# A GNN attention layer and expert FFN on eight cores: mask bound 2, a copy of v, two mask loads, the residual and an addition moved, and the last output transfer issued by ScalarE

## The chip, the cores and the metric

The kernel runs on the 8 cores of one Trainium2 chip, one batch element of x on each core, with no exchange between the cores. The metric is the device time in microseconds (us) of the slowest core. The engines of a core are TensorE (PE, with its weight loads as PEld), VectorE (DVE), ScalarE (ACT), GpSimd (POOL) and SyncE (SP), which here only issues transfers.

## The reference

For x of 8 x 1024 x 128 and an integer mask adj of 1024 x 1024 it computes two residual layers:

```python
x = x + gnn(layernorm(x), adj)
x = x + ffn(layernorm(x))

# gnn: q, k, v = x @ W.T + b in 4 heads of 32; keys in 8 chunks of 128
scores = clip(q @ k.T / sqrt(32), -10, 10); scores = where(adj == 0, -10, scores)
attn = softmax(scores, over the 128 keys of each chunk)
ctx = sum over the chunks of attn @ v
out = layernorm(ctx @ Wo.T + bo + x) * gamma + beta

# ffn: 8 experts, the best 2 of each token weighted by a softmax of their gate logits
h = relu(x @ W1[e] + b1[e]); y = h @ W2[e] + b2[e]; out = sum over e of combine[e] * y
```

## The kernel before

**Work and order.** Each core handles its 1024 tokens as two query chunks of 512 (`QC`). A step g = 0 to 15 (`G`) is one pair of query chunk (g // 8) and key chunk (g % 8). Each engine has a program written out by hand, and the engines meet only through semaphores. Whatever stands first in an engine's program and waits holds up all that is behind it.

**One step g.** TensorE makes the scores of four heads, two at a time (`scores(g, pair)`, L522), into two PSUM buffers. VectorE clips a pair (`clip`, L944): the upper limit is a constant and the lower one is the `bound` tile, made from adj so that a masked entry is forced to the value of -10. ScalarE takes the exponential (`exp`, L757). Two steps later (`LAG_PV`) TensorE sums over keys (`sums`, L532) and multiplies with v (`context`, L542). ScalarE turns the sums into reciprocals (`ln_sums` L764, `one_over_sums` L770). Three steps later VectorE multiplies (`normalise`, L959) into `part_ctx`, or into `ctxs` for the first key chunk, and GpSimd adds `part_ctx` to `ctxs` (`add_context`, L357). `normalise(g)` needs the addition of g - 2.

**The mask.** SyncE loads adj in eight pieces of 512 KB, two steps each (`load_adj(i)`, L263). A piece is turned in place into bounds. GpSimd does this for pieces 0, 1, 3, 4, 6, 7, one step at a time (L376); VectorE does pieces 2 and 5, two steps at a time (L929, `make_bound`), at the ends of its steps 1 and 7 (`BOUND_AT`).

**The stacks.** q and k are needed as split high and low parts, grouped by head (`stack_q`, `stack_k`). The first 512 columns are turned by TensorE. The second 512 columns are copied by transfers from SBUF to SBUF: `stack_end` (L270) waits for the high part, issues two copies of 256 KB, waits for the low part and issues two more. `scores(8)` is the first that needs the second half of stack_q, and waits for all four copies. SyncE issues, in this order: x, consts, adj 0, rows, adj 1 to 3, w1 piece 0, the stack_k copies, adj 4, w1 piece 1, adj 5, the stack_q copies, adj 6, adj 7, four pieces of w2. All go over SyncE's one queue.

**The end of chunk 0.** When `ctxs` of chunk 0 is complete (`s_add`), TensorE runs `out_project(0)` (L554) at the end of its step 11, in front of `scores(12)`. VectorE adds the residual (`residual(0)`, L964) at the end of its step 11, then the second statistics (`stats2(0)`, L971 and L975) at step 12. GpSimd does `shift_and_scale` (L331, L335, L339) and `first_x1` (L347), and VectorE takes the third statistics (`stats3(0)`) of the result between its two clips of step 15. The normalised result (L1003) is turned and goes to the gates and the expert layers, whose 16 units of work (2 chunks of 8 experts, `up` L650 and `down` L691, L694) fill the rest. `keep_warm` issues products of the identity with itself (L584) where TensorE would wait.

**The output.** ScalarE copies each half of a chunk's result from PSUM (`copy_y`, L824), and SyncE issues four transfers of 128 KB (L321), each when its half is there.

Of the kernel before, what the change touches and what calls it, by code (L numbers as in the profile page):

```python
# [19 lines left out]
QC = 512  # L20
# [40 lines left out]

SPLIT_W2 = (5, 6, 11, 14)
RELU_IN_PSUM = (*range(3, E), *range(E + 2, NQ * E))
BOUND_AT = {1: 2, 7: 5}
BOUNDS_BY_POOL = (0, 1, 3, 4, 6, 7)
BOUND_BY_POOL_AT = {6: 12, 7: 13, 8: 14, 10: 15}
W1_PARTS_AT = {4: 2, 5: 3}
# [13 lines left out]
def build(nc, t):  # L81
    ctx = ExitStack()
    with ctx:
# [3 lines left out]
        def sem(name):  # L87
            return ctx.enter_context(nc.semaphore(name))
# [119 lines left out]

        s_st1, s_mv1, s_eps1, s_r1, s_xn = (sem(f"s_{n}") for n in ("stats1", "mean_var1", "var_eps1", "rstd1", "xn"))
        s_T, s_Te, s_proj = sem("s_xT"), sem("s_xT_copied"), sem("s_projected")  # L210
        s_hi, s_lo, s_v = sem("s_qk_upper"), sem("s_qk_lower"), sem("s_v")
        s_turned = sem("s_heads_turned")
        s_stA, s_stD = sem("s_stacks_by_act"), sem("s_stacks_by_dve")
        s_stk, s_stq = sem("s_stack_k_end"), sem("s_stack_q_end")
# [40 lines left out]
        def _(sp):  # L255
# [35 lines left out]
            load_adj(4)  # L291
            load_w1(1)
            load_adj(5)
            stack_end(0, 4, s_stq)
            load_adj(6)
            load_adj(7)
            for i in range(W_PIECES):
                load_w2(i)
# [14 lines left out]

            for c in range(NQ):
                spread_weights(c)
            for i in range(2 * NQ):

                c, half = divmod(i, 2)
                cols = slice(QC // 2 * half, QC // 2 * (half + 1))
                sp.wait_ge(s_ye, i + 1)  # L320
                sp.dma_start(t["out"][:, QC // 2 * i:QC // 2 * (i + 1)], ysb[c][:, cols]).then_inc(s_out, 16)  # L321
# [3 lines left out]
        def _(pool):  # L325
# [111 lines left out]
            for i in range(LAG_NORM + 1, G + LAG_NORM):  # L437
                if i == 15:
                    pool.wait_ge(s_x2, 1)
                add_context(i - LAG_NORM)  # L440
                if i in W1_PARTS_AT:
                    weight_parts(W1_PARTS_AT[i])
                if i == 11:
                    add_beta()
                if i == 14:
                    pick_rows()
                if i == 12:
                    shift_and_scale(0)
                    shift_and_scale(1)
                if i == 13:  # L450
                    shift_and_scale(2)
                    first_x1()
                if i in W2_PARTS_AT:
                    weight_parts(W_PIECES + W2_PARTS_AT[i])
                if i in BOUND_BY_POOL_AT:
                    make_bound(BOUND_BY_POOL_AT[i])
                if i == 17:
                    pool.wait_ge(s_b2, 16)
                    into_parts(b2_raw[:, :], [part[:, :] for part in b2], 2 * W_PIECES)
# [17 lines left out]
        def _(pe):  # L477
# [57 lines left out]
            def context(g):  # L535
                qc, k = chunk_of(g)
                if g == 0:
                    pe.wait_ge(s_v, 2)
                if g >= 2:
                    pe.wait_ge(s_pc, g - 1)  # L540
                for h in range(H):
                    q = pe.matmul(pctx[g % 2][DH * h:DH * (h + 1), :], v[:, k, DH * h:DH * (h + 1)],  # L542
                                  probs[g % 3][:, h, :], start=True, stop=True)
                q.then_inc(s_U, 1)
# [181 lines left out]
        def _(act):  # L726
# [93 lines left out]
            def copy_y(c):  # L820
                act.wait_ge(s_dn, (c + 1) * E)
                for half in range(2):
                    cols = slice(QC // 2 * half, QC // 2 * (half + 1))
                    act.activation(ysb[c][:, cols], down_bank[c][:, cols], ACT.Copy).then_inc(s_ye, 1)  # L824

            def copy_x1():

# [4 lines left out]
            for i in range(G):  # L832
                if i == 13:
                    rstd_of(mv2[:, :, :], rstd2[:, :], s_mv2, 1, s_eps2, s_r2)
                if i == 15:
                    ln_sums(i - LAG_LN)
                    one_over_sums(i - LAG_INV)
                    rstd_of(mv3[:, :, :], rstd3[:, :], s_mv3, 1, s_eps3, s_r3)
                exp(i, 0)
                if i == 0:  # L840
                    upper_part(1, 1, pctx[0], 3)
                if i == 1:
                    copy_v(0, pctx[1], 4)
                if LAG_LN <= i < 15:
                    ln_sums(i - LAG_LN)
                exp(i, 1)
                if i == 1:
                    copy_v(1, pctx[0], 5)
                if i == 2:
                    upper_part(0, 1, misc, 6)  # L850
                if LAG_INV <= i < 15:
                    one_over_sums(i - LAG_INV)
# [30 lines left out]
        def _(dve):  # L883
# [30 lines left out]
            def copy_stack(which, h):  # L914
                dve.wait_ge(s_turned, turned_at(which, h))
                dve.tensor_scalar(stack[which][:, h, 0:QC], stack_banks[which][h], 1.0, None, ALU.mult)\
                    .then_inc(s_stD, 1)

            def output_bias():


# [10 lines left out]
            def clip(g, pair):  # L932

                qc, k = chunk_of(g)
                if pair == 0:
                    if g // ADJ_KT in BOUNDS_BY_POOL:
                        dve.wait_ge(s_boundp, ADJ_KT * BOUNDS_BY_POOL.index(g // ADJ_KT) + g % ADJ_KT + 1)
                    elif g % ADJ_KT == 0:
                        dve.wait_ge(s_bound, list(BOUND_AT.values()).index(g // ADJ_KT) + 1)
                if g >= 2:  # L940
                    dve.wait_ge(s_p, 2 * (g - 2) + pair + 1)
                dve.wait_ge(s_S, 2 * g + pair + 1)
# [146 lines left out]
            for i in range(G):  # L1089
                clip(i, 0)  # L1090
                if i == 0:
                    copy_stack(1, 3)
                if i == 3:
                    lower_part(0, 1, misc, 4)
                if i == G - 1:
                    stats3(0)
                clip(i, 1)
                if i == 12:
                    stats2(0)
                if i == 0:  # L1100
                    lower_part(1, 1, pctx[0], 3)
# [1 line left out]
                    normalise(i - LAG_NORM)  # L1103
                if i in BOUND_AT:
                    make_bound(BOUND_AT[i])
                if i == 11:
                    residual(0)
            norm3(0)
            normalise(G - 3)
            lower_x2()  # L1110
# [91 lines left out]
```

## Time and profile before

| | |
|---|---|
| time, median of 3 runs | 135.84 us (135.61 to 135.98) |
| profiled execution | 135.71 us |
| its span, slowest core (first to last instruction) | 133.8 us |
| spans of the 8 cores | 133.1 to 133.8 us |
| busy in the span: PE, DVE, ACT, POOL | 123.3, 106.0, 101.9, 103.3 us |
| TensorE's granted clock, mean of the core | 1.000 |

The profile is one execution. A time of the trace counts from the first instruction of the core; the execution's own time holds 1.9 us more than the span. "Idle before" a row is the time in which its engine did nothing, with what ended it. Instructions of one engine overlap a little, so a successor starts somewhat before start plus duration.

### The profile page before, as it was taken

The numbers are of one execution on the slowest core, as the hardware profiler recorded it, in microseconds if no ns is written. First come the engines' busy times: TensorE is split into PE (matmuls) and PEld (weight loads), VectorE is DVE, ScalarE is ACT, GpSimd is POOL, SyncE is SP. The second block draws the span as 40 slices with busy tenths as digits, with TensorE's granted clock in tenths as the row PEclk, the third lists the DMA queues.
The fourth block names the chain that finished last, engine by engine and source line by source line (L and its number), as shares of the span: only waits on it lengthen the run. The fifth ranks groups of instructions, "written<-read, shape, count | busy, mean of one in ns | idle before, by whom it ended". The sixth has DMA issues, their size and how long they took to land.

```text
span 133.8 us, 2139 instructions; the slowest of 8 cores (133.1 to 133.8 us)
## 1 busy us (share of the span) xinstructions
PE 123.3 (92%) x669; PEld 73.0 (55%) x669; DVE 106.0 (79%) x210; ACT 101.9 (76%) x168; POOL 103.3 (77%) x90
## 2 busy tenths in 40 slices
PE   5869979999997999998989999998999999999990
PEld 5837456323333333523334656786888667888860
DVE  1588979599999999899893857599945386989980
ACT  3138568989997999789987299199897399688821
POOL 7418999959998999999988969979969255433570
PEclk9999999999999999999999999999999999999999
DMA  4989639999999200000000002891000005940002
GB/s 127 216 205 333 200 80 135 139 354 213 145 222 386 72 0 0 0 2 5 0 0 0 0 0 31 89 306 56 2 0 0 0 10 164 225 160 0 0 0 78
DMA packets 6122, 13.23 MB, mean 99 GB/s; under 512 B 704, under 2 KB 1360, under 8 KB 6112
## 3 DMA queue, kind: packets, MB, share of 16 engines
q1 hardware_dynamic: 6112, 13.11, 40.8%
q8 instruction: 5, 0.08, 0.3%
q14 instruction: 5, 0.04, 0.1%
HBM read 10.45 MB, written 0.56 MB: 82 GB/s over the span
## 4 chain that ended last, share of the span: by engine, by line
PE 38%; POOL 22%; DVE 14%; DMA 10%; issue 8%; ACT 4%; SPq 1%; ACTq 0%; POOLq 0%; DVEq 0%
PE scores L650 12%; POOL ctxs L357 8%; DMA adj<-in_adj 7%; POOL adj L376 6%; PE pden L691 6%; PE pden L694 3%; PE pctx L691 3%; POOL w_lo L364 3%; DMA xall<-in_x 3%; DVE st L971 2%; DVE weighted L1133 2%; ACT relu L810 2%; DVE clipped L944 2%; POOL xall L416 2%; PE pctx L694 1%
## 5 line engine op out<-in xcount | busy, mean ns | idle before, releaser
L466 POOL TENSOR_TENSOR hid_lo<-weighted,hid_hi 128x512 fp32r<-128x512 f32 x23 | 29.7, 1311 | 13.6 <-ACT hid_hi L818 13.6
L944 DVE SCALAR_TENSOR_TENSOR clipped<-scores,adj 128x1024 f32<-128x1024 f32 x32 | 37.8, 1215 | 2.5 <-ACT probs L757 1.4
L757 ACT ACTIVATE probs<-clipped 128x1024 f32<-128x1024 f32 x32 | 33.6, 1052 | 4.9 <-DVE clipped L944 4.1
L376 POOL TENSOR_SCALAR adj<-adj 128x512 f32<-128x512 int32 x12 | 23.2, 1950 | 5.3 <-DVE xn L900 3.1
L522 PE MATMUL scores<-stack_q,stack_k 128*128 128x512 f32 x64 | 20.0, 425 | 2.7 <-DVE clipped L944 1.5
L357 POOL TENSOR_TENSOR ctxs<-ctxs,part_ctx 128x512 f32<-128x512 f32 x14 | 18.1, 1290 | 2.4 <-DVE part_ctx L959 1.2
L522 PEld LDWEIGHTS scores<-stack_q,stack_k 128*128 128x128 f32 x64 | 10.5, 188 | 16.7 <-DVE clipped L944 13.4
L818 ACT ACTIVATE hid_hi<-weighted 128x512 fp32r<-128x512 f32 x32 | 18.5, 637 | 0.0
L542 PE MATMUL pctx<-probs,v 128*32 128x512 f32 x128 | 16.7, 594 | 0.5 <-DVE part_ctx L959 0.5
L532 PE MATMUL pden<-probs,ones 128*32 128x512 f32 x128 | 17.0, 605 | 0.0
L810 ACT ACTIVATE scores<-scores,consts 128x512 f32<-128x512 f32 x22 | 13.7, 663 | 2.9 <-PE scores L650 2.9
L1133 DVE TENSOR_TENSOR weighted<-scores,spread 128x512 f32<-128x512 f32 x22 | 14.0, 678 | 1.6 <-DMA spread<-comb_rows_dram 1.1
L650 PE MATMUL scores<-x_hi,w_hi 128*128 128x512 f32 x32 | 13.3, 415 | 0.4 <-DVE weighted L1133 0.4
L650 PE MATMUL scores<-x_lo,w_hi 128*128 128x512 f32 x32 | 12.5, 391 | 0.0
L650 PE MATMUL scores<-x_hi,w_lo 128*128 128x512 f32 x32 | 12.5, 391 | 0.0
L1141 DVE TENSOR_TENSOR hid_lo<-weighted,hid_hi 128x512 fp32r<-128x512 f32 x9 | 10.6, 1181 | 0.7 <-ACT hid_hi L818 0.7
L364 POOL TENSOR_TENSOR w_lo<-w_raw,w_hi 128x512 fp32r<-128x512 f32 x8 | 10.3, 1289 | 0.7
L770 ACT ACTIVATE rden<-lnden 128x512 f32<-128x512 f32 x16 | 9.9, 622 | 0.1
L542 PEld LDWEIGHTS pctx<-probs,v 128*32 128x32 f32 x128 | 3.9, 110 | 10.4 <-issue 7.8
L959 DVE TENSOR_TENSOR part_ctx<-pctx,rden 128x512 f32<-128x512 f32 x14 | 9.5, 679 | 0.0
L764 ACT ACTIVATE lnden<-pden 128x512 f32<-128x512 f32 x16 | 9.3, 583 | 0.0
L584 PE MATMUL misc<-ident 128*128 128x128 f32 x42 | 7.0, 332 | 1.6 <-POOL ident L391 1.6
(165 smaller groups left out, 204.3 us busy)
## 6 DMA issues: line engine op xcount, KB each, us to landing
adj<-in_adj SPq DMA_DIRECT2D x8, 512.0 KB, 11.6
spread<-comb_rows_dram SPq DMA_DIRECT2D x12, 256.0 KB, 6.4
w_raw<-in_w SPq DMA_DIRECT2D x2, 512.0 KB, 10.8
w_raw<-in_w SPq DMA_DIRECT2D x4, 256.0 KB, 10.3
xall<-in_x SPq DMA_DIRECT2D x2, 256.0 KB, 3.4
stack_k<-k_hi SPq DMA_DIRECT2D x2, 256.0 KB, 4.9
stack_k<-k_lo SPq DMA_DIRECT2D x2, 256.0 KB, 7.2
stack_q<-q_hi SPq DMA_DIRECT2D x2, 256.0 KB, 9.1
```

The lines of the kernel that those rows point to most:

```text
L357: pool.tensor_tensor(ctxs[qc][:, :], ctxs[qc][:, :], part_ctx[g % 2][:, :], ALU.add).then_inc(s_add, 1)
L376: pool.tensor_scalar(bound[:, qc, k, :], adj[:, qc, k, :], 0, HALF, ALU.is_equal, ALU.subtract)\
L466: pool.tensor_tensor(hid[n % HIDS][1][:, k, :], act_m[n % HIDS][:, k, :], hid[n % HIDS][0][:, k, :].bitcast(F32), ALU.subtract).then_inc(( ...
L522: q = pe.matmul(sc[pair][:, i, :], stack[1][:, h, P * k:P * (k + 1)], stack[0][:, h, QC * qc:QC * (qc + 1)], start=True, stop=True)
L532: q = pe.matmul(pden[DH * h:DH * (h + 1), :], ones[:, :], probs[g % 3][:, h, :], start=True, stop=True)
L542: q = pe.matmul(pctx[g % 2][DH * h:DH * (h + 1), :], v[:, k, DH * h:DH * (h + 1)], probs[g % 3][:, h, :], start=True, stop=True)
L650: q = pe.matmul(sc[n % 2][:, k, :], w[:, e, cols], x[:, :], start=(at == 0), stop=(at == 2))
L757: act.activation(probs[g % 3][:, heads, :], clipped[g % 2][:, heads, :], ACT.Exp, scale=-CLIP / HALF)\
L810: act.activation(relu_of(n, k), sc[n % 2][:, k, :], ACT.Relu, bias=b1[:, e * HC + k:e * HC + k + 1]).then_inc(s_relu, 1)
L818: act.activation(hid[n % HIDS][0][:, k, :], act_m[n % HIDS][:, k, :], ACT.Copy).then_inc(s_hh, 1)
L944: dve.scalar_tensor_tensor(out=clipped[g % 2][:, heads, :], in0=sc[pair][:, :, :], scalar=HALF, in1=bound[:, qc, k, :].unsqueeze(1).to_bro ...
L1133: dve.tensor_tensor(act_m[n % HIDS][:, k, :], relu_of(n, k), weight, ALU.mult)\
```

## The change

- Bound piece 2 is made by VectorE in step 0, after `copy_stack(1, 3)` and before the second clip, in place of the end of step 1.
- The copy of v's second half leaves ScalarE (after its second exponential of step 1) for VectorE (between the clips of step 2), with a semaphore of its own for `context(0)`.
- SyncE issues adj 6 before the stack_q copies, and then waits until these have landed before it issues adj 7 and w2.
- `residual(0)` moves from the end of VectorE's step 11 to step 12, behind both clips and directly ahead of `stats2(0)`.
- GpSimd's `add_context(10)` moves behind `shift_and_scale(2)` and `first_x1()`.
- The last of the four output transfers is issued by ScalarE after its own copy; SyncE issues three and waits for all four.
- All `keep_warm` products stay.

```diff
@@ -61,7 +61,8 @@
 
 SPLIT_W2 = (5, 6, 11, 14)
 RELU_IN_PSUM = (*range(3, E), *range(E + 2, NQ * E))
-BOUND_AT = {1: 2, 7: 5}
+BOUND_AT = {7: 5}
+FIRST_BOUND = 2
 BOUNDS_BY_POOL = (0, 1, 3, 4, 6, 7)
 BOUND_BY_POOL_AT = {6: 12, 7: 13, 8: 14, 10: 15}
 W1_PARTS_AT = {4: 2, 5: 3}
@@ -208,7 +209,7 @@
 
         s_st1, s_mv1, s_eps1, s_r1, s_xn = (sem(f"s_{n}") for n in ("stats1", "mean_var1", "var_eps1", "rstd1", "xn"))
         s_T, s_Te, s_proj = sem("s_xT"), sem("s_xT_copied"), sem("s_projected")
-        s_hi, s_lo, s_v = sem("s_qk_upper"), sem("s_qk_lower"), sem("s_v")
+        s_hi, s_lo, s_v, s_vd = sem("s_qk_upper"), sem("s_qk_lower"), sem("s_v"), sem("s_v_by_dve")
         s_turned = sem("s_heads_turned")
         s_stA, s_stD = sem("s_stacks_by_act"), sem("s_stacks_by_dve")
         s_stk, s_stq = sem("s_stack_k_end"), sem("s_stack_q_end")
@@ -291,8 +292,9 @@
             load_adj(4)
             load_w1(1)
             load_adj(5)
+            load_adj(6)
             stack_end(0, 4, s_stq)
-            load_adj(6)
+            sp.wait_ge(s_stq, STACK_LOADS * 16)
             load_adj(7)
             for i in range(W_PIECES):
                 load_w2(i)
@@ -313,7 +315,7 @@
 
             for c in range(NQ):
                 spread_weights(c)
-            for i in range(2 * NQ):
+            for i in range(2 * NQ - 1):
 
                 c, half = divmod(i, 2)
                 cols = slice(QC // 2 * half, QC // 2 * (half + 1))
@@ -437,7 +439,8 @@
             for i in range(LAG_NORM + 1, G + LAG_NORM):
                 if i == 15:
                     pool.wait_ge(s_x2, 1)
-                add_context(i - LAG_NORM)
+                if i != 13:
+                    add_context(i - LAG_NORM)
                 if i in W1_PARTS_AT:
                     weight_parts(W1_PARTS_AT[i])
                 if i == 11:
@@ -450,6 +453,7 @@
                 if i == 13:
                     shift_and_scale(2)
                     first_x1()
+                    add_context(i - LAG_NORM)
                 if i in W2_PARTS_AT:
                     weight_parts(W_PIECES + W2_PARTS_AT[i])
                 if i in BOUND_BY_POOL_AT:
@@ -535,9 +539,11 @@
             def context(g):
                 qc, k = chunk_of(g)
                 if g == 0:
-                    pe.wait_ge(s_v, 2)
+                    pe.wait_ge(s_v, 1)
                 if g >= 2:
                     pe.wait_ge(s_pc, g - 1)
+                elif g == 0:
+                    pe.wait_ge(s_vd, 1)
                 for h in range(H):
                     q = pe.matmul(pctx[g % 2][DH * h:DH * (h + 1), :], v[:, k, DH * h:DH * (h + 1)],
                                   probs[g % 3][:, h, :], start=True, stop=True)
@@ -822,6 +828,9 @@
                 for half in range(2):
                     cols = slice(QC // 2 * half, QC // 2 * (half + 1))
                     act.activation(ysb[c][:, cols], down_bank[c][:, cols], ACT.Copy).then_inc(s_ye, 1)
+                    if c == NQ - 1 and half == 1:
+                        act.wait_ge(s_ye, 2 * NQ)
+                        act.dma_start(t["out"][:, QC * c + QC // 2:QC * (c + 1)], ysb[c][:, cols]).then_inc(s_out, 16)
 
             def copy_x1():
 
@@ -844,8 +853,6 @@
                 if LAG_LN <= i < 15:
                     ln_sums(i - LAG_LN)
                 exp(i, 1)
-                if i == 1:
-                    copy_v(1, pctx[0], 5)
                 if i == 2:
                     upper_part(0, 1, misc, 6)
                 if LAG_INV <= i < 15:
@@ -916,6 +923,11 @@
                 dve.tensor_scalar(stack[which][:, h, 0:QC], stack_banks[which][h], 1.0, None, ALU.mult)\
                     .then_inc(s_stD, 1)
 
+            def copy_v(c, bank, count):
+                dve.wait_ge(s_proj, count)
+                dve.tensor_scalar(v[:, TC * c:TC * (c + 1), :].rearrange("p n d -> p (n d)"), bank[:, :], 1.0, None, ALU.mult)\
+                    .then_inc(s_vd, 1)
+
             def output_bias():
 
 
@@ -936,7 +948,7 @@
                     if g // ADJ_KT in BOUNDS_BY_POOL:
                         dve.wait_ge(s_boundp, ADJ_KT * BOUNDS_BY_POOL.index(g // ADJ_KT) + g % ADJ_KT + 1)
                     elif g % ADJ_KT == 0:
-                        dve.wait_ge(s_bound, list(BOUND_AT.values()).index(g // ADJ_KT) + 1)
+                        dve.wait_ge(s_bound, (FIRST_BOUND, *BOUND_AT.values()).index(g // ADJ_KT) + 1)
                 if g >= 2:
                     dve.wait_ge(s_p, 2 * (g - 2) + pair + 1)
                 dve.wait_ge(s_S, 2 * g + pair + 1)
@@ -1090,12 +1102,16 @@
                 clip(i, 0)
                 if i == 0:
                     copy_stack(1, 3)
+                    make_bound(FIRST_BOUND)
+                if i == 2:
+                    copy_v(1, pctx[0], 5)
                 if i == 3:
                     lower_part(0, 1, misc, 4)
                 if i == G - 1:
                     stats3(0)
                 clip(i, 1)
                 if i == 12:
+                    residual(0)
                     stats2(0)
                 if i == 0:
                     lower_part(1, 1, pctx[0], 3)
@@ -1103,8 +1119,6 @@
                     normalise(i - LAG_NORM)
                 if i in BOUND_AT:
                     make_bound(BOUND_AT[i])
-                if i == 11:
-                    residual(0)
             norm3(0)
             normalise(G - 3)
             lower_x2()
```

## Rows read from the trace of the kernel before

**Rows 1.** The page's busy time, share of the span and instructions of each engine.
```profile
PE 123.3 (92%) x669; PEld 73.0 (55%) x669; DVE 106.0 (79%) x210; ACT 101.9 (76%) x168; POOL 103.3 (77%) x90
```

**Rows 2.** Chain that ended last, core 6: start us, us, what.
```profile
0.72 3.43 DMA xall<-in_x
...
65.40 1.30 POOL xall L347
```

**Rows 3.** PE alone in one stretch: length, busy (instructions), clock, DMA share, GB/s.
```profile
42.30:54.10 11.80, 11.77 (x84) 1.00 0.16 60
```

**Rows 4.** Timeline of PE: start us, us, line, operation [idle before].
```profile
41.41 1.15 PE L522 MATMUL scores<-stack_q,stack_k 128*128 128x512 f32 x4 [0.83 <-DMA stack_q<-q_lo]
...
44.34 1.21 PE L522 MATMUL scores<-stack_q,stack_k 128*128 128x512 f32 x4
...
53.39 1.13 PE L554 MATMUL misc<-consts,ctxs 128*128 128x128 f32 x8
54.27 1.18 PE L522 MATMUL scores<-stack_q,stack_k 128*128 128x512 f32 x4
```

**Rows 5.** Timeline of DVE.
```profile
17.54 1.23 DVE L944 SCALAR_TENSOR_TENSOR clipped<-scores,adj 128x1024 f32<-128x1024 f32 x1 [0.88 <-PE scores L522]
...
21.60 0.68 DVE L929 TENSOR_SCALAR adj<-adj 128x1024 f32<-128x1024 int32 x1
...
41.26 1.15 DVE L929 TENSOR_SCALAR adj<-adj 128x1024 f32<-128x1024 int32 x1
42.33 2.34 DVE L944 SCALAR_TENSOR_TENSOR clipped<-scores,adj 128x1024 f32<-128x1024 f32 x2
...
45.21 2.35 DVE L944 SCALAR_TENSOR_TENSOR clipped<-scores,adj 128x1024 f32<-128x1024 f32 x2
...
54.56 0.69 DVE L964 TENSOR_TENSOR res<-misc,xn 128x512 f32<-128x512 f32 x1 [0.46 <-PE misc L554]
55.16 2.34 DVE L944 SCALAR_TENSOR_TENSOR clipped<-scores,adj 128x1024 f32<-128x1024 f32 x2
...
66.73 0.87 DVE L971 BATCH_NORM_STATS2 st<-xall 128x6 f32<-128x128 f32 x4 [0.53 <-POOL xall L347]
```

**Rows 6.** SP's issues of adj 1 and 2: us from issue to landing.
```profile
DMA to landing us min/median/max: 10.2/10.6/11.0
```

**Rows 7.** SP's issues of adj 4, 5: durations ns, starts us; then to landing.
```profile
L263 SPq DMA_DIRECT2D adj<-in_adj x2: 477/539/601, 20.7 to 21.8; - x2
DMA to landing us min/median/max: 9.6/12.0/14.4
```

**Rows 8.** The same of w1 piece 1, issued between them at 21.3.
```profile
DMA to landing us min/median/max: 11.0/11.0/11.0
```

**Rows 9.** The same of the four stack_q copies, the last two's starts shown.
```profile
L270 SPq DMA_DIRECT2D stack_q<-q_lo x2: 610/614/617, 28.6 to 29.2; - x2
DMA to landing us min/median/max: 8.5/9.9/12.0
```

**Rows 10.** The same of adj 6 and 7.
```profile
L263 SPq DMA_DIRECT2D adj<-in_adj x2: 590/692/794, 29.9 to 30.5; - x2
DMA to landing us min/median/max: 12.3/12.7/13.0
```

**Rows 11.** A stretch, all engines' busy us; at the end clock, DMA share, GB/s.
```profile
31.20:38.70 7.50, 7.50 (x52) 2.90 (x52) 7.40 (x9) 7.50 (x11) 7.42 (x7) 1.00 1.07 145
```

**Rows 12.** Timeline of POOL.
```profile
42.31 1.92 POOL L376 TENSOR_SCALAR adj<-adj 128x512 f32<-128x512 int32 x1 [0.45 <-DMA adj<-in_adj]
```

**Rows 13.** Timeline of ACT.
```profile
68.05 0.30 ACT L730 ACTIVATE mv<-mv,eps 128x4 f32<-128x4 f32 x1 [0.42 <-DVE mv L975]
...
130.66 0.66 ACT L824 ACTIVATE lnden<-pden 128x256 f32<-128x256 f32 x2 [2.65 <-PE pden L694]
```

**Rows 14.** SP's last two output issues: durations ns, starts us; then to landing.
```profile
L321 SPq DMA_DIRECT2D out_dram<-lnden x2: 332/382/432, 131.1 to 131.4; - x2
DMA to landing us min/median/max: 1.8/1.9/1.9
```

## The prediction

> **What bounds the kernel now.** I read the engine shares first [rows 1]: from 55% to 92% busy, so no share names a bound, and the end of each wait has to be read stage by stage. The chain of waits came next [rows 2]. Up to 20 us it passes through the projections and first scores; then it hangs on adj load 4 (the mask of g = 8 and 9), issued at 20.7 and landed 9.6 us later, at 30.3 [rows 7]. From there it runs through GpSimd without a real gap to `first_x1` (L347), which ends at 66.70 [rows 2]; then come the third statistics (L971), the gates and the expert layers. A chain names one route. So I looked at how far behind the other engines are, because every edit here lightens GpSimd or re-orders VectorE, and what that wins is what the second route leaves.
>
> The second route is TensorE. In the 11.80 us from 42.30 to 54.10 it is busy for 11.77 [rows 3], and its timeline shows why: the scores of g = 8 and 9 start at 41.41 and 44.34, and this period of 2.93 us, filled by scores, `sums` and `context`, repeats up to `out_project(0)` at 53.39 and the scores of g = 12 at 54.27 [rows 4]. VectorE follows: a `clip` starts 0.87 us after its scores begin (45.21 after 44.34), so clip(12,0) could start at 54.27 + 0.87 = 55.14, and it starts at 55.16. The residual (54.56, 0.69 long) is hidden in front of it. From 55.16 VectorE works almost without a gap until it idles 0.53 us, and begins the third statistics at 66.73 when GpSimd's x1 comes [rows 5]. So the TensorE and VectorE route is only 0.53 us behind GpSimd's.
>
> That second route starts with a transfer: TensorE stood 0.83 us until 41.41 for the last piece of stack_q [rows 4]. That piece was issued at 29.2 and took 12.0 us, so it landed at 41.2 [rows 9]. On this number the forecast hangs. It also means that anything won or lost by TensorE before 40.6 is settled there.
>
> **The change part by part.**
>
> *Bound 2 moved* (VectorE, 0.68 us, at 21.60). It now stands in the 0.88 us in which VectorE waited for scores, 16.66 to 17.54 [rows 5]. Its data, adj load 2, was issued at 3.5 and landed 11.0 us later, at 14.5 [rows 6], so it need not wait. Cost 0. It frees 0.6 us near 21.6.
>
> *Copy of v's second half from ScalarE to VectorE.* On VectorE it costs what another 128x512 instruction on a PSUM operand costs, 0.69 us (the residual's row [rows 5]; 0.60 from start to start), behind clip(2,0), just where bound 2 freed as much. So clip(2,1) stays put. ScalarE is relieved of one instruction there. Sum 0.
>
> If bound 2 took the 1.15 us that the same instruction takes at 41.26 instead of 0.68 [rows 5], clip(0,1) would slip by 0.3 us. I take 0.68, for its old place is the nearer one in time and in GpSimd's work (L376 beside both). Both this slip and any relief of ScalarE (a gain of 0.6 at most, the size of the copy) end in the wait for stack_q, for which TensorE was ready at 41.41 - 0.83 = 40.58, so neither moves the sum. The Trainium skill ("SBUF — State Buffer", Who interferes with whom) has a harsher rule: a VectorE instruction in a two-port mode and one of GpSimd exclude each other and the later one blocks fully. By it bound 2 could stand for one GpSimd bound, 1.92 us by its row [rows 12], in front of clip(0,1); TensorE would be ready for g = 8 at about 42.5 and the sum would still be the one below. Neither 0.68 nor 1.15 shows such a block.
>
> *adj 6 ahead of stack_q, adj 7 behind a wait for it.* SyncE issued adj 6 at 29.9, after the four stack_q copies; now it goes out near 22.3, behind adj 5. The transfer engines have no gap to hide it in: from 31.2 to 38.7 they are fully busy (share 1.07) at 145 GB/s [rows 11], the pace of the SBUF to SBUF copies. The load's price is read from two loads of its kind at the end of the same backlog: adj 6 landed at 29.9 + 12.3 = 42.2, adj 7 at 30.5 + 13.0 = 43.5, 1.3 us apart for 512 KB [rows 10]. What stands ahead of stack_q pushes it by its own time, so the last piece lands at 42.5 instead of 41.2. The bounds of this term: 0, if the last piece was held up by adj 6, adj 7 and the w2 loads behind it, which the new wait keeps away; 2.0, since w1 piece 1 landed at 21.3 + 11.0 = 32.3 [rows 8], 2.0 us after adj 4. I take 1.3, the row of the same load. That the first stack_q copy (26.5 + 8.5 = 35.0) landed before adj 5 (21.8 + 14.4 = 36.2) [rows 7, 9] shows that landings are not strictly ordered, and is why the 0 stays in. The Trainium skill ("DMA: Bandwidth & Descriptors", Queues, rings and completion order) speaks against this edit: each of the 16 engines takes the descriptors of one ring in order, so a load put ahead is served ahead; only completion is not ordered across engines. By the first half the sum is the one here; the second is what leaves rival 1 a chance.
>
> What follows the late stack_q: scores(8,0) at 42.7 instead of 41.41. Behind that matmul stand `sums(6)` and `context(6)`, for which ScalarE and VectorE wait in their turn; TensorE, having no gap until 54.1, carries the 1.3 us on to the scores of g = 12 (55.57). VectorE's slack at clip(8,0) is only 42.33 - (41.41 + 0.87) = 0.05. GpSimd gains its wait of 0.45 us for adj 6 before 42.31 [rows 12], which helps no one then. adj 7, issued at 42.6, lands within the 9.6 us of adj 4, the quickest adj load shown from a full queue; this queue is empty, where 128 KB took 1.9 us [rows 14], so I take 4. GpSimd takes its first bound two periods after the one at 42.31, near 48.2; w2 comes later still. Both stay hidden.
>
> *Residual moved behind clip(12,1).* VectorE wins 55.16 - 55.14 = 0.02 in front of clip(12,0), which waits for its scores, and the residual's 0.60 now lies in the stretch before 66.2 where VectorE has no gap. Cost +0.6 on VectorE's route.
>
> *add_context(10) behind first_x1.* x1 is finished one GpSimd addition earlier, about 1.25 us: near 65.4 instead of 66.70. The addition itself is first wanted by normalise(12), which stands behind the third statistics and clip(15,1). If everything that GpSimd waits for is as late as VectorE below (1.9), x1 comes at 67.3.
>
> *Together at the third statistics.* VectorE arrives at 66.73 - 0.53 + 1.3 - 0.02 + 0.60 = 68.08, later than x1; before it was 66.73. Loss 1.3 us: the 0.53 of waiting that goes pays for the residual, and the delay of stack_q stays whole. Behind it VectorE, TensorE and ScalarE form one chain to the end. ScalarE had 0.42 us to spare before the third rstd (68.05 [rows 13]); its clips come 1.9 late against 1.3, so it is 0.15 late for it, under the cover of clip(15,1) and normalise(12) on VectorE, which wants the rstd after them. Without that cover it would cost the 0.15.
>
> *Last transfer on ScalarE.* ScalarE's second copy ends at 130.66 + 0.66 = 131.32 [rows 13]; SyncE issued its transfer at 131.45, behind the third [rows 14]. ScalarE can issue at 131.37: -0.08, landing as SyncE's, 1.9 us. Bounds: -0.13 (no delay at all), and +1.5 if the first transfer that an engine issues takes what the first of x took (3.43 us for 256 KB [rows 2]).
>
> **Sum.** Profiled span 133.8 + 1.3 - 0.08 = 135.0; execution 135.71 + 1.2 = 136.9. The median of the runs shown, 135.84, is 0.13 above the profiled one, so 137.0 us. Its own range, with stack_q 0.8 to 2.0 us late, is 136.5 to 137.7.
>
> **Rivals.**
> 1. The edit does not push stack_q: what kept its last piece was the traffic behind it, or the load in front is absorbed by landings out of order. For it: adj 5 landing after a copy issued later. Against it: the saturated queue. TensorE then starts as before, VectorE arrives at 66.20 - 0.02 + 0.60 = 66.78, nothing is won, and the output gives -0.08: 135.8. It decides below about 0.5 us of delay. 0.18.
> 2. Faster: stack_q is not late and the residual's 0.6 is hidden, because TensorE and not VectorE sets the clips of g = 13 to 15. Then the statistics start at 66.20: -0.53 - 0.08, 135.2. For it: TensorE is 92% busy and sets the clips up to g = 12. Against it: VectorE shows no idle in front of these clips. 0.08.
> 3. ScalarE's first transfer is dear, half of the +1.5 or more: 137.8 with the delay, 136.5 without. For it: x's landing; against it, that one is a read twice the size. 0.06.
> The forecast has 0.68.
>
> A measurement of this kernel tells about 0.3% (0.4 us) from no change. Slower by more: forecast and rival 3, 0.74; the same 0.18; faster 0.08. The range takes in rival 1 and the late end: 135.6 to 137.7.
>
> **What the profile after would show.** Right: stack_q's last copy landing near 42.5, a wait of TensorE for it near 2 us, scores(8,0) near 42.7; GpSimd's wait for adj 6 gone; no wait of VectorE for x1; bound 2 at 16.7 with 0.68; the third statistics near 68.0; an output issue of ScalarE right behind its copy. Wrong: stack_q landed by 41.5, TensorE catching up between 42 and 54, or statistics below 67.

## The result: 0.46% slower

The changed kernel takes 136.36 us (median of 20 runs) against 135.78 us for the kernel before (20 runs). The ratio is 1.0046, with an interval from 1.0033 to 1.0059, which is 0.45 to 0.80 us. The forecast was 137.0 us, 1.2 us above the kernel before, in a range from 135.6 to 137.7. One of the 20 runs, at 147.88 us with two cores at a granted clock of 0.83, is left out of the ratio, and so are such runs of every kernel below. The profiled execution took 136.20 us with a span of 134.4 us on its slowest cores, 0 and 6.

The lines below are core 6's, as those of before. First the timeline of VectorE in the changed kernel (start us, us, line, operation, idle before):

```profile
16.27 0.69 DVE L941 TENSOR_SCALAR adj<-adj 128x1024 f32<-128x1024 int32 x1
17.23 1.23 DVE L956 SCALAR_TENSOR_TENSOR clipped<-scores,adj 128x1024 f32<-128x1024 f32 x1 [0.28 <-PE scores L526]
...
40.95 1.03 DVE L941 TENSOR_SCALAR adj<-adj 128x1024 f32<-128x1024 int32 x1
42.38 2.36 DVE L956 SCALAR_TENSOR_TENSOR clipped<-scores,adj 128x1024 f32<-128x1024 f32 x2 [0.41 <-PE scores L526]
...
55.20 2.36 DVE L956 SCALAR_TENSOR_TENSOR clipped<-scores,adj 128x1024 f32<-128x1024 f32 x2 [0.95 <-PE scores L526]
57.47 0.68 DVE L976 TENSOR_TENSOR res<-misc,xn 128x512 f32<-128x512 f32 x1
...
66.89 0.86 DVE L983 BATCH_NORM_STATS2 st<-xall 128x6 f32<-128x128 f32 x4
...
69.79 1.84 DVE L1015 TENSOR_SCALAR x<-xall,mv,rstd 128x128 f32<-128x128 f32 x4
...
77.52 0.64 DVE L1068 TENSOR_SCALAR comb<-comb 128x32 fp32r<-128x32 f32 x1
```

Bound 2 sits in its gap (the wait before clip(0,1) falls from 0.88 to 0.28 us [rows 5]). The residual stands behind the clips of g = 12. The wait of 0.53 us before the third statistics has gone, yet they start at 66.89, no earlier than the 66.73 of [rows 5]. Two lines at the end are long, though nothing in the change touches them: L1015, called x2 below (the normalised result, four instructions, of which the longest took 1067 ns and the median one 334), and L1068, called comb (the combine weights).

```profile
L1015 DVE TENSOR_SCALAR x<-xall,mv,rstd x4: 334/334/1067, 69.8 to 71.3; 128x128 f32<-128x128 f32 x4
```

The same two in the kernel before:

```profile
69.63 1.11 DVE L1003 TENSOR_SCALAR x<-xall,mv,rstd 128x128 f32<-128x128 f32 x4
...
77.36 0.18 DVE L1056 TENSOR_SCALAR comb<-comb 128x32 fp32r<-128x32 f32 x1
```

TensorE after, which answers to [rows 4]: it waits 1.28 us instead of 0.83 for stack_q.

```profile
39.22 1.04 PE L548 MATMUL pctx<-probs,v 128*32 128x512 f32 x8
41.55 1.15 PE L526 MATMUL scores<-stack_q,stack_k 128*128 128x512 f32 x4 [1.28 <-DMA stack_q<-q_lo]
...
54.35 1.17 PE L526 MATMUL scores<-stack_q,stack_k 128*128 128x512 f32 x4
```

SyncE's issues after, which answer to [rows 7, 9, 10]: adj 4 to 6, the stack_q copies (last two starts), and adj 7, each with its times to landing (the line under an issue line gives them; for stack_q it covers all four copies).

```profile
L264 SPq DMA_DIRECT2D adj<-in_adj x3: 432/444/600, 20.4 to 22.0; - x3
DMA to landing us min/median/max: 9.5/12.3/15.5
...
L271 SPq DMA_DIRECT2D stack_q<-q_lo x2: 601/618/635, 28.2 to 28.8; - x2
DMA to landing us min/median/max: 9.8/11.1/12.6
...
L264 SPq DMA_DIRECT2D adj<-in_adj x1: 334/334/334, 41.4 to 41.4; - x1
DMA to landing us min/median/max: 6.2/6.2/6.2
```

The first stack_q copy takes 9.8 us instead of 8.5, so the front of the four is pushed by the forecast 1.3. The last takes 12.6 instead of 12.0, so the end is pushed by 0.6 only. And the end is what TensorE waits for: it landed at 28.8 + 12.6 = 41.4, not at 42.5. adj 7, issued behind the wait, took 6.2 us where 4 had been taken. It landed at 47.6 and stayed hidden, for GpSimd first turned it at 48.13.

GpSimd after, and below it the last two of these instructions in the kernel before:

```profile
60.13 1.27 POOL L359 TENSOR_TENSOR ctxs<-ctxs,part_ctx 128x512 f32<-128x512 f32 x1 [1.15 <-DVE part_ctx L971]
...
64.97 1.29 POOL L349 TENSOR_TENSOR xall<-xall,res 128x512 f32<-128x512 f32 x1
66.22 2.71 POOL L359 TENSOR_TENSOR ctxs<-ctxs,part_ctx 128x512 f32<-128x512 f32 x2
68.88 1.88 POOL L387 TENSOR_TENSOR pick<-ident 16x1024 fp32r<-16x1024 f32 x1
...
76.83 1.28 POOL L366 TENSOR_TENSOR w_lo<-w_raw,w_hi 128x512 fp32r<-128x512 f32 x1
```

```profile
67.89 1.88 POOL L385 TENSOR_TENSOR pick<-ident 16x1024 fp32r<-16x1024 f32 x1
...
75.95 1.28 POOL L364 TENSOR_TENSOR w_lo<-w_raw,w_hi 128x512 fp32r<-128x512 f32 x1
```

x1 (L349) is ready at 66.26 and not awaited. `pick_rows` now runs from 68.88 to 70.76 and lies across VectorE's x2 (from 69.79). The weight part that starts at 76.83 ends at 78.11, and VectorE's comb instruction, begun at 77.52, ends at 78.16. In both places one VectorE instruction ends just after GpSimd's does: comb 0.05 us after, and the long one of x2 (the first: 69.79 + 1.07 = 70.86) 0.10 us after.

**A ledger over all cores.** The start of a core's work differs by up to 1.2 us between cores and executions, as x lands early or late. So three starts are read from each core: its first clip, its third statistics, and its last output copy. Stage A is the first of these to the second, stage B the second to the third. The median over the 8 cores of the profiled execution, and the extremes:

| kernel | A, us | B, us | x2, us | comb, us | ratio of times |
|---|---|---|---|---|---|
| before | 51.70 (51.49 to 51.90) | 63.93 | 1.11 | 0.18 | 1 |
| after | 51.82 (51.45 to 52.36) | 64.41 | 1.84 to 1.87 | 0.64 to 0.69 | 1.0046 |
| SyncE's part alone | 51.68 (51.49 to 52.31) | 63.95 | 1.11 | 0.18 | 1.0007 |
| changed, without the wait | 52.74 (52.46 to 54.58) | 64.42 | 1.84 to 1.87 | 0.65 to 0.68 | 1.0123 |
| changed, wait first | 53.98 (52.73 to 56.64) | 64.41 | 1.82 to 1.86 | 0.62 to 0.67 | 1.0306 |
| changed, old order | 51.88 (51.69 to 52.15) | 64.41 | 1.84 to 1.87 | 0.65 to 0.68 | 1.0019 |
| changed, pick_rows early | 52.41 (52.19 to 52.56) | 63.93 | 1.10 to 1.11 | 0.18 | 1.0031 |
| changed, residual back | 51.17 (51.06 to 51.52) | 64.41 | 1.85 to 1.92 | 0.66 to 0.74 | 1.0002 |
| changed, outputs by SyncE | 51.88 (51.45 to 52.14) | 64.44 | 1.84 to 1.87 | 0.64 to 0.71 | 1.0053 |
| regrouped | 51.46 (51.23 to 52.47) | 63.93 | 1.10 to 1.11 | 0.18 | 0.9973 |
| regrouped, new order | 51.53 (51.20 to 52.99) | 63.93 | 1.10 to 1.11 | 0.18 | 0.9986 |
| GpSimd's order alone | 51.73 (51.63 to 51.79) | 63.92 | 1.10 to 1.11 | 0.18 | 0.9999 |

The rows below the second are the experiments of the next section.

Stage B is 0.48 us longer, on seven of the eight cores by nearly the same amount (63.91 to 63.97 before, 64.38 to 64.46 after; core 0 was at 64.24 before). That is the comb instruction's 0.46. Stage A loses 0.12 in the median and 0.46 on the worst core (51.90 to 52.36, core 6). The 0.58 us of the medians are about the sum of the two middle values, 0.12 + 0.48. On core 6 the stages add up to 0.93, but its clips started 0.30 us earlier in the profiled execution after the change, and the two profiled executions differ by 0.49.

The median of stage A hides two groups. In the kernel before, TensorE waited 0.73 to 0.83 us for stack_q on the even cores and showed no wait for it on the odd ones; in the changed kernel with SyncE's old order it was the odd ones (0.87 to 0.97, against 0.34 at most). Which half is late changes from kernel to kernel, for a reason that no run here shows, so landings are compared below over all eight cores where it matters.

### The profile page after: what moved, and what is told of

The parts are those of the page before. It is cut to its first block, busy times and chain, and to the rows that moved or that the text cites. A ratio compares the mean times of both kernels' runs of the same rounds, so it can differ in the third digit from the quotient of the medians.

```text
span 134.4 us, 2140 instructions; the slowest of 8 cores (132.9 to 134.4 us)
## 1 busy us (share of the span) xinstructions
PE 124.0 (92%) x669; PEld 73.8 (55%) x669; DVE 107.9 (80%) x211; ACT 101.8 (76%) x167; POOL 103.9 (77%) x90
## 4 chain that ended last, share of the span: by engine, by line
PE 61%; DVE 16%; DMA 9%; issue 4%; ACT 4%; SPq 2%; POOL 0%; DVEq 0%; POOLq 0%
PE scores L656 12%; DMA stack_q<-q_lo 9%; PE scores L526 7%; PE pden L536 7%; PE misc L590 6%; PE pden L697 6%; DVE clipped L956 5%; PE pctx L548 5%; PE pden L700 3%; PE pctx L697 3%; DVE st L983 2%; DVE weighted L1147 2%; SPq L271 2%; PE pctx L700 1%; PE pctx L496 1%
## 5 line engine op out<-in xcount | busy, mean ns | idle before, releaser
L378 POOL TENSOR_SCALAR adj<-adj 128x512 f32<-128x512 int32 x12 | 23.8, 1995 | 3.4 <-DMA adj<-in_adj 3.4
L816 ACT ACTIVATE scores<-scores,consts 128x512 f32<-128x512 f32 x22 | 13.6, 661 | 2.9 <-PE scores L656 2.9
L656 PE MATMUL scores<-x_lo,w_hi 128*128 128x512 f32 x32 | 12.6, 392 | 0.0
L590 PE MATMUL misc<-ident 128*128 128x128 f32 x42 | 7.9, 362 | 1.6 <-POOL ident L393 1.6
```

What stands on the lines that cost most here:

```text
L378: pool.tensor_scalar(bound[:, qc, k, :], adj[:, qc, k, :], 0, HALF, ALU.is_equal, ALU.subtract)\
L590: pe.matmul(misc[:, 0:P], ident[:, :], ident[:, :], start=True, stop=True)
L656: q = pe.matmul(sc[n % 2][:, k, :], w[:, e, cols], x[:, :], start=(at == 0), stop=(at == 2))
```

## Experiments

All ratios are to the kernel before, timed on the same chip.

**SyncE's part alone.**

```diff
 # kernel before
-            stack_end(0, 4, s_stq)
             load_adj(6)
+            stack_end(0, 4, s_stq)
+            sp.wait_ge(s_stq, STACK_LOADS * 16)
             load_adj(7)
```

> The kernel before with SyncE's part of the change alone (adj 6 ahead of the stack_q copies, then the wait). If the late stack_q is the whole cost: TensorE starts the scores of g = 8 about 0.5 us later than before, GpSimd still ends x1 last at the third statistics (its wait for adj 6 goes, 0.45 us), so the statistics start within 0.2 us of before and the time is 135.6 to 136.0, ratio 1.000. If the full price of one load (1.3 us) came through: statistics 0.8 later, ratio 1.006.

135.81 us, ratio 1.0007 (0.9999 to 1.0016). Stage A is 51.68, stage B 63.95, x2 1.11, comb 0.18. The edit costs nothing measurable by itself, but not because VectorE's 0.5 us of waiting for x1 takes a delay up. In the profiled execution TensorE waits over 1 us for stack_q on two cores only, 2 and 4: 1.37 and 1.25 us, against 0.77 and 0.73 before. Stage A is 0.46 and 0.36 us longer on them, and VectorE still waits 0.46 and 0.47 us for x1. Core 2:

```profile
59.35 1.28 POOL L358 TENSOR_TENSOR ctxs<-ctxs,part_ctx 128x512 f32<-128x512 f32 x1 [0.47 <-DVE part_ctx L960]
...
66.67 0.87 DVE L972 BATCH_NORM_STATS2 st<-xall 128x6 f32<-128x128 f32 x4 [0.46 <-POOL xall L348]
```

GpSimd, freed of its wait for adj 6, waits for VectorE's `part_ctx` instead, and x1 comes later with it. On these two cores most of the delay goes through; the time of the whole kernel shows at most a little of it.

**Without the new wait.**

```diff
 # changed kernel
             stack_end(0, 4, s_stq)
-            sp.wait_ge(s_stq, STACK_LOADS * 16)
             load_adj(7)
```

> The changed kernel without the wait ahead of adj 7: adj 7 and w2 are queued directly behind stack_q, as adj 6 was before. Theory A (the load in front costs its own 1.3 us, and the wait bought 0.8 us of it back by keeping traffic off the slowest transfer engines): the last piece of stack_q lands near 42.3, TensorE waits about 2 us, time 0.6 to 0.8 us above the changed kernel, ratio to the kernel before 1.009. Theory B (the load in front costs only about 0.5 us in any case, the wait is idle): stack_q as in the changed kernel, ratio 1.0045.

138.21 us, ratio 1.0123 (1.0079 to 1.0166). Core 6's TensorE and the landing of its stack_q copies:

```profile
42.50 0.70 PE L525 MATMUL scores<-stack_q,stack_k 128*128 128x512 f32 x2 [1.72 <-DMA stack_q<-q_lo]
...
DMA to landing us min/median/max: 9.6/11.1/13.1
```

The last copy takes 13.1 us: 1.1 more than before, 0.5 more than with the wait. Over the eight cores it takes 12.8 to 13.6 us (median 13.05), and with the wait 12.0 to 12.6 (median 12.25). Stage A is 52.74, 0.9 above the changed kernel. So the wait, by holding adj 7 and w2 back, gives 0.8 us of the landing back. That the time is worse than theory A's 1.009 is left open: six runs spread from 136.4 to 140.8 us, and one core of the profile (core 2) lies 1.4 us above the next in stage A.

**Wait first, adj 6 behind it.**

```diff
 # changed kernel
-            load_adj(6)
             stack_end(0, 4, s_stq)
             sp.wait_ge(s_stq, STACK_LOADS * 16)
+            load_adj(6)
             load_adj(7)
```

> The changed kernel with the wait kept but adj 6 behind it, so nothing stands in front of stack_q and nothing competes behind it. Theory A: stack_q lands 0.5 to 0.8 us earlier than in the kernel before (near 40.5), TensorE waits little; but adj 6 lands near 44.5, so GpSimd waits over 2 us for it and x1 comes 2 us late, ratio 1.01 or more. Theory B: stack_q lands as before (41.2), the same GpSimd wait.

139.99 us, ratio 1.0306 (1.0287 to 1.0325). Core 6: the stack_q copies, TensorE and GpSimd.

```profile
DMA to landing us min/median/max: 8.5/10.0/11.1
```

```profile
40.57 0.96 PE L526 MATMUL scores<-stack_q,stack_k 128*128 128x512 f32 x3
```

```profile
46.10 1.93 POOL L378 TENSOR_SCALAR adj<-adj 128x512 f32<-128x512 int32 x1 [4.29 <-DMA adj<-in_adj]
```

With the same front of the queue as the kernel before and nothing behind, the first copy lands in the same 8.5 us and the last in 11.1 instead of 12.0, and TensorE does not wait at all. The eight cores agree: the last copy takes 10.8 to 11.1 us here (median 11.0), 11.6 to 12.0 in the kernel before, and 11.8 to 12.2 (median 12.05) in the next experiment, which differs from this one only in what SyncE issues behind stack_q. This shows the traffic behind stack_q as the cause of 0.9 us of its lateness on core 6 in the kernel before. Against the changed kernel's 12.25, it also prices adj 6 in front, with nothing behind, at 1.25 us. The cost of this order is GpSimd's 4.29 us of waiting for adj 6 (1.7 to 5.3 over the cores); the kernel as a whole is 4.2 us slower. The size of this wait was underrated (over 2 us was expected).

**SyncE's old order in the changed kernel.**

```diff
 # changed kernel
-            load_adj(6)
             stack_end(0, 4, s_stq)
-            sp.wait_ge(s_stq, STACK_LOADS * 16)
+            load_adj(6)
             load_adj(7)
```

> The changed kernel with SyncE's old order and no wait; all other edits kept. If stack_q's delay is most of the loss: TensorE's scores of g = 8 at the place of the kernel before, VectorE reaches the third statistics at the same time as before (the residual pays for the 0.53 us of waiting), ratio 1.000 to 1.001. If the loss is GpSimd's later pick_rows holding VectorE's instructions (x2 1.84 us instead of 1.11, the copy of the weights 0.65 instead of 0.18), it stays: those two durations remain long and the ratio is 1.003 or more.

136.06 us, ratio 1.0019 (1.0010 to 1.0029), between the two expectations. Stage A is 51.88 but its worst core is 52.15 instead of 52.36. Stage B is 64.41 still, with x2 at 1.84 to 1.87 and comb at 0.65 to 0.68. The long instructions do not come from the transfers. Against the changed kernel, SyncE's new order costs 0.30 us of time here (136.06 to 136.36; the two intervals do not touch). In the kernel before, it cost 0.22 us at most by the interval of its run. Why it costs less there is not settled.

**pick_rows moved out of the way.**

```diff
 # changed kernel, GpSimd
             for i in range(LAG_NORM + 1, G + LAG_NORM):
+                if i == 12:
+                    pick_rows()
                 if i != 13:
                     add_context(i - LAG_NORM)
...
-                if i == 14:
-                    pick_rows()
```

> The changed kernel with GpSimd's pick_rows (1.88 us) moved from behind addition 11 to in front of addition 9, where GpSimd waits 1.15 us for VectorE. Theory C (GpSimd's pick_rows, now 1 us later, holds VectorE's x2 instructions, and the lateness it passes on makes GpSimd's weight parts hold the copy of the combine weights): x2 falls from 1.84 to 1.11 us, the copy from 0.65 to 0.18, x1 comes about 0.7 us later than in the changed kernel and just in time, and the time falls by about 0.4 us to 136.0, ratio 1.002. If the long instructions have another cause, or are covered by TensorE: they stay long or the time stays at 136.4, ratio 1.0045.

136.14 us, ratio 1.0031 (1.0021 to 1.0042). Core 6, VectorE and GpSimd:

```profile
69.77 1.11 DVE L1015 TENSOR_SCALAR x<-xall,mv,rstd 128x128 f32<-128x128 f32 x4
...
77.49 0.18 DVE L1068 TENSOR_SCALAR comb<-comb 128x32 fp32r<-128x32 f32 x1
```

```profile
58.84 1.89 POOL L387 TENSOR_TENSOR pick<-ident 16x1024 fp32r<-16x1024 f32 x1
...
65.54 1.29 POOL L349 TENSOR_TENSOR xall<-xall,res 128x512 f32<-128x512 f32 x1
66.79 2.71 POOL L359 TENSOR_TENSOR ctxs<-ctxs,part_ctx 128x512 f32<-128x512 f32 x2
...
76.09 1.28 POOL L366 TENSOR_TENSOR w_lo<-w_raw,w_hi 128x512 fp32r<-128x512 f32 x1
```

Stage B falls to 63.93, the value before, on every core. Theory C holds: with GpSimd idle beside x2, and its weight part over (77.37) when comb begins, both durations are normal. Stage A rises to 52.41, because x1 (L349) has become the last to come again on some cores (VectorE waits 0.5 us for it there). So only 0.15% is won, and the interval overlaps the changed kernel's.

**Residual back at step 11.**

```diff
 # changed kernel, VectorE
                 if i == 12:
-                    residual(0)
                     stats2(0)
...
+                if i == 11:
+                    residual(0)
```

> The changed kernel with residual(0) at the end of VectorE's step 11 again. Forecast's account (the residual costs 0.6 us behind clip(12,1) and nothing in front of clip(12,0)): VectorE reaches the third statistics 0.55 us earlier than in the changed kernel, part_ctx(9) and GpSimd's chain come 0.6 earlier, pick_rows ends about when x2 begins, so little of the blocking is left; time 135.5 to 135.8, ratio 0.998 to 1.001. If TensorE and not VectorE sets the clips of g = 13 to 15: no gain, 136.3.

135.80 us, ratio 1.0002 (0.9991 to 1.0013). Stage A is 51.17: 0.65 less than in the changed kernel and 0.53 less than before. So VectorE's old wait for x1 is won in full once the residual is out of the way, with stack_q still late. Stage B stays at 64.41 with x2 at 1.85 to 1.92 us, against the expectation that little of the blocking would be left. Core 6:

```profile
67.35 1.89 POOL L387 TENSOR_TENSOR pick<-ident 16x1024 fp32r<-16x1024 f32 x1
```

```profile
68.17 1.92 DVE L1015 TENSOR_SCALAR x<-xall,mv,rstd 128x128 f32<-128x128 f32 x4
```

GpSimd does not wait for `part_ctx` before addition 9 here (it waited 1.15 us in the changed kernel), and pick_rows still lies across x2. So the moved residual is not what brought the two together. What remains is the order on GpSimd: two additions now stand between x1 and pick_rows, one before.

**All outputs on SyncE.**

```diff
 # changed kernel
-            for i in range(2 * NQ - 1):
+            for i in range(2 * NQ):
...
-                    if c == NQ - 1 and half == 1:
-                        act.wait_ge(s_ye, 2 * NQ)
-                        act.dma_start(t["out"][:, QC * c + QC // 2:QC * (c + 1)], ysb[c][:, cols]).then_inc(s_out, 16)
```

> The changed kernel with all four output transfers on SyncE. If ScalarE's issue saves what its row shows (0.08 us of queueing, less 0.1 us of longer landing): no difference, 136.3 to 136.5, ratio 1.0045. If ScalarE's queue is a cost of its own, at the start of the kernel too: 136.0 or less.

136.45 us, ratio 1.0053 (1.0037 to 1.0068), not to be told from the changed kernel. In that kernel ScalarE's copy, its issue and the landing are:

```profile
131.29 0.66 ACT L830 ACTIVATE lnden<-pden 128x256 f32<-128x256 f32 x2 [2.65 <-PE pden L700]
131.98 0.37 ACTq L833 DMA_DIRECT2D out_dram<-lnden  x1
...
DMA to landing us min/median/max: 2.0/2.0/2.0
```

It issues 0.03 us after its copy, where SyncE took 0.13 [rows 13, 14], and lands in 2.0 us instead of 1.9. Nothing is left of the difference.

**A version meant to beat both.**

```diff
 # changed kernel with SyncE's old order and residual(0) back at step 11; GpSimd:
+            add_beta()
             for g in range(8, 10):
                 make_bound(g)
             for i in range(LAG_NORM + 1, G + LAG_NORM):
+                if i == 12:
+                    pick_rows()
                 if i != 13:
                     add_context(i - LAG_NORM)
...
-                if i == 11:
-                    add_beta()
-                if i == 14:
-                    pick_rows()
```

> A version meant to beat both: the changed kernel with SyncE's old order, the residual back at step 11, GpSimd's add_beta (2.39 us) in front of bounds 8 and 9, where GpSimd waits 1.8 us for adj 4, and pick_rows in front of addition 9. x1 then comes before VectorE is ready, VectorE's wait of 0.53 us goes and nothing of GpSimd lies beside x2. By the account so far 135.2 us, ratio 0.996. If GpSimd's chain is longer than counted (bound 8 0.6 us later, additions held up) or stack_q still sets the pace: 135.8, ratio 1.000.

135.24 us, ratio 0.9973 (0.9953 to 0.9993): the fastest kernel of the study. Stage A is 51.46 and stage B 63.93. Core 6's GpSimd does add_beta while adj 4 is on its way:

```profile
27.83 2.39 POOL L417 TENSOR_TENSOR xall<-xall,rows 128x1024 f32<-128x1024 f32 x1
30.20 1.92 POOL L377 TENSOR_SCALAR adj<-adj 128x512 f32<-128x512 int32 x1
```

Of the 0.53 us of waiting it keeps about half in the median. On two cores stage A is 52.4, and core 0 shows why: GpSimd's shifted chain makes out_project(0) wait.

```profile
54.41 1.13 PE L558 MATMUL misc<-consts,ctxs 128*128 128x128 f32 x8 [1.31 <-POOL ctxs L358]
```

**The same with SyncE's new order.**

```diff
 # regrouped version
-            stack_end(0, 4, s_stq)
             load_adj(6)
+            stack_end(0, 4, s_stq)
+            sp.wait_ge(s_stq, STACK_LOADS * 16)
             load_adj(7)
```

> The regrouped version with SyncE's order of the changed kernel (adj 6 ahead of stack_q, then the wait). If the late stack_q costs what the changed kernel shows once VectorE has no spare 0.53 us (0.3 to 0.5 us on the slowest core): 135.6, ratio 0.999 to 1.000. If adj 6's earlier landing helps GpSimd's chain more than that: 135.0, ratio 0.995.

135.58 us, ratio 0.9986 (0.9969 to 1.0002). Stage A 51.53, with one core at 52.99. The old order is the better one here or equal; the intervals overlap.

**GpSimd's order alone.**

```diff
 # kernel before, GpSimd: the regrouped version's edits, and
-                add_context(i - LAG_NORM)
+                if i != 13:
+                    add_context(i - LAG_NORM)
...
                     first_x1()
+                    add_context(i - LAG_NORM)
```

> The kernel before with GpSimd's order alone changed (add_beta in front of bounds 8 and 9, pick_rows in front of addition 9, addition 10 behind first_x1). Bound 2, the copy of v, the residual, SyncE's order and the outputs are as before. If bound 2, the copy of v and ScalarE's output are worth nothing: the same as the regrouped version, ratio 0.997. If they carry part of its gain: 0.999 to 1.000.

135.70 us, ratio 0.9999 (0.9988 to 1.0011). Stage A 51.73, stage B 63.92. The gain has gone, and VectorE shows where on every core (core 6 here):

```profile
40.85 1.61 DVE L930 TENSOR_SCALAR adj<-adj 128x1024 f32<-128x1024 int32 x1
42.38 2.34 DVE L945 SCALAR_TENSOR_TENSOR clipped<-scores,adj 128x1024 f32<-128x1024 f32 x2
```

Bound 5 takes 1.55 to 1.68 us here, 1.12 to 1.38 in the regrouped version, and clip(8,0) waits for it. Whether the copy of v or bound 2 has any other share in the regrouped version was not tried one by one.

## Why the prediction was right or wrong, step by step

- **The direction** was right, and so was the reading that an earlier x1 can win 0.53 us and no more: with the residual put back, stage A falls by 0.53 against before. The reading has a limit that the prediction did not name. A delay of VectorE is not absorbed in these 0.53 us, for GpSimd needs VectorE's `part_ctx` to make x1; SyncE's part alone shows it on cores 2 and 4.
- **Bound 2 and the copy of v** cost nothing that shows, as forecast; they were not tried alone. Bound 2 took 0.69 us in its gap on core 6, 0.68 to 1.12 over the cores.
- **adj 6 ahead of stack_q: the term that was mis-sized.** Forecast 1.3 us; measured 0.45 on core 6 (TensorE's wait 0.83 to 1.28; 0.6 by the landing), 0.30 in the time by SyncE's old order. The 1.3 was the right price of the load in front (1.25 with nothing behind, by the medians of the last landing, 11.0 and 12.25 us). What failed was to take the new wait as worth nothing: the last piece of stack_q was held up by the traffic behind it, by 0.8 us (13.05 against 12.25) to 1.05 us (12.05 against 11.0), and the wait takes that away. Rival 1's mechanism was real, working against the forecast's one in the same edit. Two of the prediction's own signs of being wrong came on core 6: stack_q landed at 41.4 (the sign was 41.5), and the third statistics started at 66.89 (the sign was 67).
- **The residual's 0.6 us** behind clip(12,1): right; putting it back gives 0.65 in stage A. So rival 2, which hid it behind TensorE, is out.
- **The addition behind first_x1**: x1 came in time, as forecast. What the sum put at nothing is that pick_rows, behind the same addition, comes one addition later after x1. Before, pick_rows ended 3.08 us after x1, just behind the start of x2 (2.94 after x1). After, it ended 4.50 after x1, and x2 started 3.53 after.
- **"VectorE, TensorE and ScalarE form one chain to the end"**: wrong by 0.48 us, most of the 0.58 in the medians and half of the 0.93 on core 6. GpSimd is in this chain too, and pick_rows falls on VectorE's x2. The residual's 0.6 us, which makes GpSimd wait for part_ctx(9), is not the cause, as x2 stays long without it. x2's own 0.73 us is covered, for TensorE's products of the identity run until the transposes (71.92 after, 71.76 before). But GpSimd waits for x2, so its weight parts come 0.9 us later, and the last of them holds comb for 0.46 us, which nothing covers. Moving pick_rows takes both away at one stroke.
- **The two durations of bound 2 and 5**: the prediction said that neither 0.68 nor 1.15 us shows a block by GpSimd. That was wrong. GpSimd's addition in the kernel before ran until 41.86, and bound 5 ended at 42.41, 0.55 us after it, with 0.60 us of standing before. The Trainium skill ("SBUF — State Buffer", Who interferes with whom) says that when a VectorE instruction in a two-port mode meets one of GpSimd, whichever issues first holds the shared port pair for the whole instruction and the other blocks fully. The trace agrees for x2, comb and bound 5 beside a TENSOR_TENSOR of GpSimd that had begun first. It does not for bound 2 in the kernel before: it took 0.68 us inside a TENSOR_SCALAR of GpSimd that had begun at 20.49, before it, and that one grew from 1.92 to 2.26 us. The rule was weighed only for the one instruction that the change moves. It had to be asked of every VectorE instruction behind the place where GpSimd's order changes.
- **The output**: -0.08 us forecast, nothing measurable with the outputs on SyncE again. Rival 3, a dear first transfer of ScalarE, did not come: it landed in 2.0 us.

The two misses had opposite signs, so the number is in part luck. On core 6 stage A grew by 0.46 us where 1.3 was forecast, and stage B 0.47 where 0 was: 0.93 us, of which the profiled execution shows 0.6 in its span because it started 0.30 us earlier. Each error is about as large as the effect, and the forecast sum of 1.2 us was twice the measured one.

## What to carry to other kernels

A transfer is late for what stands ahead of it and also for what stands behind it, and the last piece to land is the one to measure; a wait that holds later loads back can be worth more than a place further forward. A wait of one engine for another is a reserve for work that is moved into it (here the residual, once x1 came earlier). It is none for a delay that reaches the other engine too, as the late stack_q did through `part_ctx`. When a change shifts one engine by a microsecond, check which of its instructions come to lie beside the other engine's on a shared resource, for instructions that nobody edited may grow there.

## What was not expected of the hardware

- A VectorE TENSOR_SCALAR from SBUF to SBUF that begins beside a TENSOR_TENSOR of GpSimd already under way does not slow down in proportion but stands until that one ends. In the changed kernel comb took 0.64 to 0.69 us, against 0.18 alone (ending 0.05 after GpSimd on core 6); x2 took 1.84 to 1.87, against 1.11, all of it in one of its four instructions; bound 5 ended 0.55 us after GpSimd's addition, with 0.68 as its shortest length. Beside GpSimd's own TENSOR_SCALAR on int32 the picture is mixed: bound 2 took 0.68 or 0.69 us on most cores of the two kernels, and 0.82 to 1.15 on others.
- The last of four stack_q copies needed 11.1 us with nothing behind it, 12.0 with adj 6, adj 7 and w2 behind, 12.6 with adj 6 ahead and nothing behind, and 13.1 with adj 6 ahead and the rest behind (core 6 each time), while the first needed 8.5, 8.5, 9.8 and 9.6. Over all eight cores the last needed 10.8 to 11.1, 11.6 to 12.0, 12.0 to 12.6 and 12.8 to 13.6.
